# A four-layer graph network on one core: the nodes' chunk taken three turns ahead of the edges' chunk in three of its stages

## The chip, the cores and the metric

The kernel runs on one core of one Trainium2 chip. The metric is the time of one execution on the device in microseconds. The engines are called as in the profile: PE (TensorE, with PEld for its weight loads), DVE (VectorE), ACT (ScalarE), POOL (GpSimd) and SP (SyncE, which issues most of the transfers).

## What is computed

A graph of 100,000 nodes with 32 features and 50,000 edges, sorted by destination, goes through four layers. Every layer has the form below; `_Lk` gathers rows at the edges' sources, sums them over edges of one destination, and multiplies by small weights.

```python
edge_index = jnp.stack([src, dst])
h = jnp.maximum(_layernorm(x, axis=-1), 0.0)
x = x + _L0_gnn_ref(h, W, src, dst)                    # segment_sum(h[src], dst) @ W
h = jnp.maximum(_layernorm(x, axis=-1), 0.0)
x = x + _L1_gnn_ref(h, edge_attr, src, dst, ...)       # attention over the edges, then (h + g) @ W1 + b1
h = jnp.maximum(_layernorm(x, axis=-1), 0.0)
x = x + _L2_gnn_ref(h, edge_index, ...)                # two mean-aggregating layers, relu between them
h = jnp.maximum(_layernorm(x, axis=-1), 0.0)
x = x + _L3_gnn_ref(h, src, dst, W, bias)              # degree-normalised sum, relu
```

## The kernel before, in words

The nodes are cut into 49 chunks of 2048 and the edges into 49 chunks of 1024. The program is a row of stages, each a block that all engines enter and leave together: constants and index preparation; the gather of the destinations' own rows; layer zero (`layer0`); the two stages of layer one (logits, sums) with a softmax between them; the two halves of layer two (`layer2_first` and `layer2_second`, called 2a and 2b here, as the tiles' names `l2a_` and `l2b_`); and layer three. A stage writes tables in device memory (`t01`, `t2`, `t2b`, `t3`) from which the next stage gathers, so a stage starts only after the last store of the one before has landed; at its end SP waits for its stores (line 173).

**Two kinds of chunks.** Every node is computed with the nodes as if it had no incoming edge; a node that has some is computed with the edges, and that row is the one that counts. In layer zero, 2a and 2b each engine therefore works on two streams. For a chunk of edges POOL issues eight indirect transfers (`gather`, line 366, into a ring of four slots, `SLOTS`), DVE or ACT takes the gathered rows, PE turns them, DVE scans them twice with a carry from PE between the scans, PE projects, DVE and ACT normalise, and SP stores. A chunk of nodes is loaded by SP in one piece (ring of two), turned and projected on PE, added and normalised on DVE and ACT, and stored. It needs nothing of the edges' chunk of the same stage.

**The order is written out by hand.** `skewed(NC, depth)` yields turns 0 to NC + depth - 1. In turn t an engine's program holds, in a fixed order, the steps of several chunks: `turn.late(k)` is the chunk t - k, if there is one. So the first step of chunk t, the second step of chunk t - 1, and so on, alternate on each engine, and the edges' and the nodes' steps of one turn are interleaved. An engine carries out its program strictly in this order, waiting on semaphores (`wait_ge`); SP does too, so a store or load stands behind the wait of the one before it. POOL alone has no turns in these stages: it gathers chunk after chunk, and waits only for a slot of the ring (in layer zero `ring_free`, in 2a and 2b `rows_ready`, of the chunk four back). `LATEST` is 3 in layer zero and 2b and 2 in 2a. The biases stand in the kernel before already as three bfloat16 parts (`dve_bias_parts`, `pe_bias`, line 1231), and the diff does not touch them.

Lines of the steps. Both scans of the edges: 429 and 445, the carry between them: 439 and 440, the turning: 411 (rows and the edges' own rows). Layer zero, edges: 1061 takes the gathered rows, 1237 projects, 1129 adds, 373, 374, 380, 385, 390, 396 and 397 normalise, 1168 stores; nodes: 1072, 1103, 1079, 1097, 1121, the same normalising lines on 128x512, stores 1166 and 1175. Layer 2a, edges: 1661, 1744 and 1745 (hidden layer), 1706 (relu), 1735 (output rows), 1794, 1711, store 1828; nodes: 1769, 1723, 1777, 1702, 1757, 1803, 1716, stores 1831 and 1834. Layer 2b, edges: 1661, 1992, the normalising lines and 1967 to 1970, 1914, 1908, store 2023; nodes: the normalising lines on 128x512, 1947, 1911, 1931, 1904, 1977, 1981, stores 2015 and 2017.

Of the kernel before, what the change touches and what calls it, by code (L numbers as in the profile page):

```python
# [31 lines left out]
RING = 2  # L32
SLOTS = 4
FAR = 1.0e30
# [122 lines left out]


def skewed(NC, depth):

    for t in range(NC + depth):
        yield Turn(NC, t)
# [860 lines left out]
def layer0(k):  # L1023
# [3 lines left out]
    with ExitStack() as ctx:  # L1027
# [15 lines left out]
        LATEST = 3  # L1043

        with nc.Block() as block:
# [7 lines left out]
            @block.scalar  # L1053
            def _(act):
                for turn in skewed(NC, LATEST):
                    for c in turn.late(1):
                        act.wait_ge(*k.scanned.at(c.n + 1))
                        act.activation(k.sums0[:, bass.ds(c.n * SPAN, SPAN)], s.sums[:, c.place, :], ACT.Copy)
                    for c in turn.late(0):
                        act.wait_ge(*k.gathered[c.slot].at(c.slot_uses + 1))  # L1060
                        act.activation(rows[:].rearrange("p (q f) -> p q f", f=F), ring[:, c.slot, :, 0:F], ACT.Copy  # L1061
                                       ).then_inc(k.rows_ready.sem, 1)
                        act.activation(k.table_index[:, bass.ds(c.n * Q, Q)], ring[:, c.slot, :, F].bitcast(I32), ACT.Copy
                                       ).then_inc(k.ring_free.sem, 1)
# [4 lines left out]
                    for c in turn.late(0):  # L1069
# [7 lines left out]
                    for c in turn.late(0):  # L1077
                        act.wait_ge(*k.n_columns.at(c.n + 1))
                        act.activation(n_kept[:, c.place, :], n_columns[:], ACT.Copy).then_inc(k.n_columns_kept.sem, 1)

            @block.tensor
            def _(pe):
                for turn in skewed(NC, LATEST):
# [6 lines left out]
                    for c in turn.late(1):  # L1090
# [8 lines left out]
                    for c in turn.late(0):  # L1099
                        pe_carry(pe, k, s, c.n, s.last(c.place), carry)  # L1100
                        pe.wait_ge(*k.n_rows.at(c.n + 1))
                        for part in range(4):
                            last = pe.transpose(n_columns[:, part * P:(part + 1) * P],
                                                n_rows[:].rearrange("p n f -> p (n f)")[:, part * P:(part + 1) * P], k.ident[:])
                        last.then_inc(k.n_columns.sem, 1)

            @block.vector
            def _(dve):
# [6 lines left out]
                for turn in skewed(NC, LATEST):  # L1115
                    order.enter(dve)
                    for c in turn.late(2):
# [5 lines left out]
                                  tn[c.place])  # L1123
                        dve.wait_ge(*k.e_stored[c.place].at(c.uses + 1))
# [9 lines left out]
                    for c in turn.late(3):  # L1134
# [4 lines left out]
                    for c in turn.late(2):  # L1139
                        ln_variance(dve, k, k.n_ln, c.n, tn[c.place])  # L1140
# [5 lines left out]
            def _(sp):  # L1146
# [12 lines left out]
                for turn in skewed(NC, LATEST):  # L1159
                    for c in turn.late(0):  # L1160
# [3 lines left out]
                    for c in turn.late(2):  # L1164
                        sp.wait_ge(*k.n_ln.centred.at(c.n + 1))
                        sp.dma_start(node_rows(k.xa, c.n, k.NP), n_x[:, c.place, :]).then_inc(k.x_stored[c.place].sem, 16)
                        sp.wait_ge(*k.e_out.at(c.n + 1))
                        sp.dma_start(edge_rows(k.t01, k.NP, c.n), out[:, c.place, :, :].rearrange("p q f -> p (q f)")
                                     ).then_inc(k.e_stored[c.place].sem, 16)
                    for c in turn.late(3):  # L1170
# [494 lines left out]
def layer2_first(k):  # L1665
# [3 lines left out]
    with ExitStack() as ctx:  # L1669
# [18 lines left out]
        with nc.Block() as block:  # L1688
# [8 lines left out]
            def _(act):  # L1697
                for turn in skewed(NC, LATEST):
                    for c in turn.late(2):
# [8 lines left out]
                    for c in turn.late(2):  # L1708
# [3 lines left out]
                                       ACT.Copy).then_inc(k.e_out.sem, 1)  # L1712
                        act.wait_ge(*k.n_out.at(c.n + 1))
# [5 lines left out]
                    for c in turn.late(0):  # L1719
                        act.wait_ge(*k.e_columns.at(c.n + 1))  # L1720
                        act.activation(kept[:, c.place, :], turned, ACT.Copy).then_inc(k.e_columns_kept.sem, 1)
                        act.wait_ge(*k.n_columns.at(c.n + 1))
# [3 lines left out]
            def _(pe):  # L1726
                for turn in skewed(NC, LATEST):
# [23 lines left out]
                    for c in turn.late(2):  # L1751
# [9 lines left out]
                    for c in turn.late(0):  # L1761
                        pe_carry(pe, k, s, c.n, s.last(c.place), carry)
                        pe.wait_ge(*k.e_loaded[c.place].at(c.uses + 1))
                        pe_turn(pe, k, h2[:, c.place, :], turned).then_inc(k.e_columns.sem, 1)
                        pe.wait_ge(*k.h_loaded[c.place].at(c.uses + 1))
# [6 lines left out]
                    for c in turn.late(1):  # L1772
# [9 lines left out]
            def _(dve):  # L1782
# [4 lines left out]
                for turn in skewed(NC, LATEST):  # L1787
# [10 lines left out]
                    for c in turn.late(2):  # L1798
# [12 lines left out]
            def _(sp):  # L1811
# [4 lines left out]
                def fetch_h(c, place):  # L1816
                    sp.dma_start(n_h2[:, place, :], node_rows(k.t2, c, k.NP)).then_inc(k.h_loaded[place].sem, 16)
                    sp.dma_start(h2[:, place, :], edge_rows(k.t2, k.NP, c)).then_inc(k.e_loaded[place].sem, 16)

                for place in range(RING):  # L1820
                    sp.sem_inc(k.n_stored[place].sem, 16)
                    sp.sem_inc(k.e_stored[place].sem, 16)
                    fetch_h(place, place)
                    fetch_x(place, place)
                for turn in skewed(NC, LATEST):
                    for c in turn.late(2):
                        sp.wait_ge(*k.e_out.at(c.n + 1))
                        sp.dma_start(edge_rows(k.t2b, k.NP, c.n), out[:, c.place, :, :].rearrange("p q f -> p (q f)")
                                     ).then_inc(k.e_stored[c.place].sem, 16)
                        sp.wait_ge(*k.n_out.at(c.n + 1))  # L1830
# [5 lines left out]
                    for c in turn.late(0):  # L1836
                        if c.ahead:
                            sp.wait_ge(*k.n_columns.at(c.n + 1))
                            fetch_h(c.n + RING, c.place)
                    for c in turn.late(2):  # L1840
# [20 lines left out]
def layer2_second(k):  # L1861
# [3 lines left out]
    with ExitStack() as ctx:  # L1865
# [20 lines left out]
        with nc.Block() as block:  # L1886
# [8 lines left out]
            def _(act):  # L1895
                for turn in skewed(NC, LATEST):
                    for c in turn.late(2):
                        ln_root(act, k, k.e_ln, c.n, te[c.place])
                    for c in turn.late(1):
                        ln_root(act, k, k.n_ln, c.n, tn[c.place])  # L1900
                    for c in turn.late(2):
# [7 lines left out]
                    for c in turn.late(1):  # L1909
# [5 lines left out]
                    for c in turn.late(0):  # L1915
# [7 lines left out]
            def _(pe):  # L1923
                for turn in skewed(NC, LATEST):
                    for c in turn.late(2):
# [18 lines left out]
                    for c in turn.late(1):  # L1944
# [13 lines left out]
            def _(dve):  # L1958
# [4 lines left out]
                for turn in skewed(NC, LATEST):  # L1963
# [10 lines left out]
                    for c in turn.late(2):  # L1974
# [8 lines left out]
                    for c in turn.late(1):  # L1983
                        ln_scale(dve, k, k.n_ln, c.n, NODE_COLS, tn[c.place], n_h3[:]).then_inc(k.n_rows.sem, 1)
                    for c in turn.late(0):
                        dve_scan_alone(dve, k, s, c.n, columns)
                        dve.wait_ge(*k.x_loaded[c.slot].at(c.slot_uses + 1))
# [7 lines left out]
                    for c in turn.late(0):  # L1995
                        dve_scan(dve, k, c.n, columns, carry, s.sums[:, c.place, :])
                        ln_variance(dve, k, k.n_ln, c.n, tn[c.place])
# [5 lines left out]
            def _(sp):  # L2003
# [8 lines left out]
                for turn in skewed(NC, LATEST):  # L2012
                    for c in turn.late(2):
# [185 lines left out]
```

## Time and profile before

| | |
|---|---|
| median of 3 runs | 3990.22 us (3979.54 to 3993.91) |
| the profiled execution's own time | 3991.16 us |
| its span, first to last instruction | 3989.4 us |
| busy: POOL, DVE, PE, PEld, ACT | 73%, 53%, 53%, 38%, 20% |
| mean granted clock of PE | 0.667 of full speed |

The profile's page gives the busy time of each engine and its course over 40 slices of the span. A view by line groups equal instructions and says what ended the idle time of their engine before them. The timeline lists instructions with start and duration, and in square brackets the idle time of the engine before one and what released it; "x2" merges neighbours. "POOLq" or "PEq" there is an engine's sequencer at the border between two stages, "issue" a pause without a wait.

### The profile page before, as it was taken

To read this page: it belongs to the slowest core of one execution; us is meant where nothing else is said; L and a number is where in the kernel's file an instruction comes from. 1 tells how busy PE (TensorE), PEld (TensorE's weight loads), DVE (VectorE), ACT (ScalarE), POOL (GpSimd) and SP (SyncE) were. 2 spreads that over 40 slices of the span, in tenths; PEclk is the share of its full clock that TensorE was granted. 3 is DMA by queue.
4 is the path that set the end of the run, shared out by engine and by line. 5 is a ranking of instruction groups with operands and counts; after the bars stand their busy time and mean duration, and the time that the engine had idled before them with its cause. 6 is when DMAs were issued, how large, how long until landed. Compare 5 with 4: busy or idle time off the path is not lost. (4 is left out here: it accounts for less than half of the span.)

```text
span 3989.4 us, 32485 instructions
## 1 busy us (share of the span) xinstructions
PE 2100.7 (53%) x9590; PEld 1530.9 (38%) x9590; DVE 2132.7 (53%) x5051; ACT 814.2 (20%) x2047; POOL 2897.3 (73%) x2945
## 2 busy tenths in 40 slices
PE   1990006666588888367699986666652111111111
PEld 0220004444466767366466664555541111111111
DVE  4997817777766666699433333888861111111111
ACT  0001203333223222122233332333320000000000
POOL 5777777777577777188777775777757777777777
PEclk9995555555578788666799997666665555555555
DMA  4003514444422222122244443333320000000000
GB/s 109 14 14 105 160 44 125 128 130 133 124 53 64 61 66 61 36 80 80 86 142 146 144 143 94 104 102 102 103 87 17 16 17 18 18 18 17 19 19 13
DMA packets 252822, 300.57 MB, mean 75 GB/s; under 512 B 63116, under 2 KB 151590, under 8 KB 252620
## 3 DMA queue, kind: packets, MB, share of 16 engines
q1 hardware_dynamic: 164834, 254.84, 20.2%
q0 software_dynamic: 87808, 43.64, 8.0%
q8 instruction: 76, 1.25, 0.1%
q14 instruction: 104, 0.85, 0.1%
HBM read 164.65 MB, written 135.88 MB: 75 GB/s over the span
## 5 line engine op out<-in xcount | busy, mean ns | idle before, releaser
L366 POOL DMA_INDIRECT dest_ring<-x,dst_index x392 | 407.5, 1040 | 155.2 <-issue 118.8
L366 POOL DMA_INDIRECT l1a_ring<-table,table_index x392 | 393.8, 1004 | 143.2 <-issue 119.2
L366 POOL DMA_INDIRECT l2b_ring<-table2b,table_index x392 | 382.1, 975 | 147.7 <-issue 119.1
L2064 POOL DMA_INDIRECT out<-l_out,store_rows x392 | 392.0, 1000 | 119.4 <-issue 119.4
L366 POOL DMA_INDIRECT l_ring<-table,table_index x392 | 373.2, 952 | 143.3 <-issue 119.1
L366 POOL DMA_INDIRECT l_ring<-table,src_index x392 | 381.2, 972 | 126.1 <-issue 119.2
L366 POOL DMA_INDIRECT l2a_ring<-table,table_index x392 | 373.0, 952 | 122.5 <-issue 119.2
L429 DVE TENSOR_TENSOR_SCAN l_alone<-same,bank 128x256 f32<-128x256 bf16 x98 | 66.9, 683 | 672.7 <-PE bank L411 672.7
L411 PE MATMUL bank<-ident,l_ring 128*128 128x128 f32 x98 | 33.7, 448 | 716.8 <-DMA l_ring<-table,table_index 716.8
L411 PEld LDWEIGHTS bank<-ident,l_ring 128*128 128x128 f32 x98 | 14.2, 204 | 731.1 <-DMA l_ring<-table,table_index 731.1
L411 PE MATMUL bank<-ident,l_rows 128*128 128x128 f32 x98 | 33.7, 447 | 455.3 <-ACT l_rows L1061 455.3
L411 PEld LDWEIGHTS bank<-ident,l_rows 128*128 128x128 f32 x98 | 14.2, 204 | 469.5 <-ACT l_rows L1061 469.5
L929 DVE TENSOR_SCALAR dest_hot_lo<-dest_iota_lo,dest_lo 128x784 bf16<-128x784 f16 x392 | 168.4, 430 | 0.0
L1661 DVE TENSOR_TENSOR l2a_rows<-l2a_ring,inv_deg 128x256 f32<-128x256 f32 x49 | 20.9, 426 | 223.8 <-DMA l2a_ring<-table,table_index 223.8
L978 PE MATMUL bank<-dest_hot_lo,dest_hot_hi 128*128 128x392 bf16 x392 | 133.8, 341 | 5.0
L1316 PE MATMUL bank<-attn_parts,l1a_hidden 128*128 128x4 f32 x784 | 124.3, 291 | 17.7 <-ACT l1a_hidden L1294 17.3
L1316 PEld LDWEIGHTS bank<-attn_parts,l1a_hidden 128*128 128x128 f32 x784 | 121.4, 244 | 26.7 <-ACT l1a_hidden L1294 26.6
L979 PE MATMUL bank<-dest_hot_lo,dest_hot_hi 128*128 128x392 bf16 x392 | 129.7, 331 | 0.0
L1543 POOL TENSOR_TENSOR l1b_ln_inv<-l1b_var,l1b_power 128x8 f32<-128x8 f32 x49 | 80.3, 1638 | 53.0 <-DVE l1b_var L1626 50.3
L1777 PE MATMUL bank<-l2a_n_kept,w1r 128*128 128x512 f32 x196 | 100.1, 634 | 26.9 <-ACT l2a_n_out L1716 26.9
L445 DVE TENSOR_TENSOR_SCAN l_sums<-same,bank 128x256 f32<-128x256 bf16 x98 | 73.6, 751 | 69.8 <-PE bank L440 69.8
L1757 PE MATMUL bank<-w2lr,l2a_n_hidden 128*128 128x128 f32 x784 | 102.3, 284 | 0.0
(356 smaller groups left out, 6397.4 us busy)
## 6 DMA issues: line engine op xcount, KB each, us to landing
table<-dest_table SPq DMA_DIRECT2D x49, 264.0 KB, 3.3
l_n_h<-table SPq DMA_DIRECT2D x49, 264.0 KB, 3.1
dest_xin<-x SPq DMA_DIRECT2D x49, 256.0 KB, 3.0
l_n_x<-x SPq DMA_DIRECT2D x49, 256.0 KB, 4.0
nodes_after<-l_n_x SPq DMA_DIRECT2D x49, 256.0 KB
table<-l_n_out SPq DMA_DIRECT2D x49, 256.0 KB, 3.0
l1a_attr<-edge_attr SPq DMA_DIRECT2D x49, 256.0 KB, 3.3
edge_gaps<-l1a_gap SPq DMA_DIRECT2D x49, 256.0 KB
```

The source lines that it names most:

```text
L366: pool.indirect_dma_start(out=ring[:, slot, q, :], out_offset=None, in_=table, in_offset=bass.IndirectOffsetOnAxis(ap=index[:, n * Q + q:n ...
L411: last = pe.transpose(columns[:, h * P:(h + 1) * P], rows[:, h * P:(h + 1) * P], k.ident[:])
L429: dve.tensor_tensor_scan(t.alone[:], flat(k.same[:, bass.ds(c, 1), 0:SPAN]), columns, 0.0, ALU.mult, ALU.add).then_inc(k.scanned_alone.sem, 1)
L445: dve.tensor_tensor_scan(sums, flat(k.same[:, bass.ds(c, 1), 0:SPAN]), columns, carry, ALU.mult, ALU.add).then_inc(k.scanned.sem, 1)
L929: dve.tensor_scalar(hot_lo[:, q, :], iota_lo[:], lo[:, at], None, ALU.is_equal).then_inc(k.onehot.sem, 1)
L978: pe.matmul(counts[0], hot_hi[:, q, :], hot_lo[:, q, 0:half], start=False, stop=False)
L979: pe.matmul(counts[1], hot_hi[:, q, :], hot_lo[:, q, half:JN], start=False, stop=False).then_inc(k.counted.sem, 1)
L1316: last = pe.matmul(logit[:, h * Q + j * 4:h * Q + j * 4 + 4], hidden[:, m.place, part, j * SPAN + h * P:j * SPAN + (h + 1) * P], k.attn_pa ...
L1543: pool.tensor_tensor(t[c.place].inv, var[:, c.place, :], power[:], ALU.pow).then_inc(k.e_ln.rooted.sem, 1)
L1757: last = pe.matmul(n_rows[part // 2][:, (part % 2 * 2 + j) * P:(part % 2 * 2 + j + 1) * P], n_hidden[:, c.place, j, part * P:(part + 1) * ...
L1777: last = pe.matmul(n_hid[j][:], k.w1r[:, j * P:(j + 1) * P], n_kept[:, c.place, :], start=True, stop=True)
L2064: pool.indirect_dma_start(out=d["out"], out_offset=bass.IndirectOffsetOnAxis(ap=k.store_rows[:, c.n, q:q + 1], axis=0), in_=out[:, c.slot, ...
```

## The change

A constant `LEAD = 3` and a method `Turn.nodes(by)` are added, and `skewed` can begin at turn -LEAD. In layer zero, 2a and 2b every engine's loop begins three turns earlier, and each `late(k)` that worked on a chunk of nodes becomes `nodes(k)`: the nodes' chunk t + 3 - k where it was t - k. The order of the steps within a turn stays, the number of all instructions too. Loops that held steps of both kinds under one `late` are split. In 2a the load of the edges' own rows gets its own function and waits for the edges' turning instead of the nodes'. POOL's programs, the other stages and all arithmetic are untouched. The core of the diff; the hunks left out replace `late` by `nodes` in the same way on ACT, PE, DVE and SP.

```diff
+LEAD = 3
...
+    def nodes(self, by=0):
+
+        return self.late(by - LEAD)
+
+
+def skewed(NC, depth, lead=0):
+
+    for t in range(-lead, NC + depth):
         yield Turn(NC, t)
...
-                for turn in skewed(NC, LATEST):
+                for turn in skewed(NC, LATEST, LEAD):
                     order.enter(dve)
-                    for c in turn.late(2):
+                    for c in turn.nodes(2):
 
                         dve.wait_ge(*k.n_loaded[c.place].at(c.uses + 1))
                         dve.wait_ge(*k.n_projected.at(c.n + 1))
                         order.settle(dve.tensor_tensor(n_x[:, c.place, :], n_x[:, c.place, :], n_projected[:], ALU.add))
                         ln_centre(dve, k, k.n_ln, n_x[:, c.place, :].rearrange("p (n f) -> p n f", f=F), NODE_COLS,
                                   tn[c.place])
+                    for c in turn.late(2):
                         dve.wait_ge(*k.e_stored[c.place].at(c.uses + 1))
                         ln_scale(dve, k, k.e_ln, c.n, Q, te[c.place], out[:, c.place, :, 0:F]).then_inc(k.e_out.sem, 1)
...
-                    for c in turn.late(3):
+                    for c in turn.nodes(3):
                         dve.wait_ge(*k.n_stored[c.place].at(c.uses + 1))
                         ln_scale(dve, k, k.n_ln, c.n, NODE_COLS, tn[c.place], n_out[:, c.place, :, :]).then_inc(k.n_out.sem, 1)
...
                 def fetch_h(c, place):
                     sp.dma_start(n_h2[:, place, :], node_rows(k.t2, c, k.NP)).then_inc(k.h_loaded[place].sem, 16)
+
+                def fetch_e(c, place):
                     sp.dma_start(h2[:, place, :], edge_rows(k.t2, k.NP, c)).then_inc(k.e_loaded[place].sem, 16)
...
                     for c in turn.late(0):
                         if c.ahead:
+                            sp.wait_ge(*k.e_columns.at(c.n + 1))
+                            fetch_e(c.n + RING, c.place)
+                    for c in turn.nodes(0):
+                        if c.ahead:
                             sp.wait_ge(*k.n_columns.at(c.n + 1))
                             fetch_h(c.n + RING, c.place)
```

## Rows read from the trace of the kernel before

**Rows 1.** The page: span, and busy time, share and instructions of each engine

```profile
span 3989.4 us, 32485 instructions
...
PE 2100.7 (53%) x9590; PEld 1530.9 (38%) x9590; DVE 2132.7 (53%) x5051; ACT 814.2 (20%) x2047; POOL 2897.3 (73%) x2945
```

**Rows 2.** Two stretches (layer one's logits, 2a): length, PE, PEld, DVE, ACT, POOL, PEclk

```profile
1094.40:1607.50 513.10, 437.11 (x2200) 354.46 (x2200) 338.34 (x777) 148.58 (x429) 393.76 (x392) 0.80 0.27 63
1931.30:2423.60 492.30, 431.50 (x2381) 301.28 (x2382) 157.69 (x378) 172.96 (x373) 373.02 (x392) 0.96 0.46 139
```

**Rows 3.** Groups by line: POOL's gathers in layer zero, 2a, 2b: busy, mean, idle before

```profile
L366 POOL DMA_INDIRECT l2b_ring<-table2b,table_index x392 | 382.1, 975 | 147.7 <-issue 119.1 <-POOLq L1688 28.5
L366 POOL DMA_INDIRECT l_ring<-table,src_index x392 | 381.2, 972 | 126.1 <-issue 119.2 <-POOLq L870 6.9
L366 POOL DMA_INDIRECT l2a_ring<-table,table_index x392 | 373.0, 952 | 122.5 <-issue 119.2 <-POOLq L1535 3.3
```

**Rows 4.** Timeline, end of layer zero: start, duration, engine, line, tiles [idle before]

```profile
1078.12 0.75 DVE L445 TENSOR_TENSOR_SCAN l_sums<-same,bank 128x256 f32<-128x256 bf16 x1 [0.24 <-PE bank L440]
...
1085.47 0.30 ACT L390 ACTIVATE l_lne_dev<-l_lne_var,eps 128x8 f32<-128x8 f32 x1 [1.40 <-DVE l_lne_var L385]
...
1087.81 0.43 DVE L397 SCALAR_TENSOR_TENSOR l_out<-l_lne_centred,l_lne_inv 128x256 f32<-128x256 f32 x1
...
1089.15 2.34 SPq L1175 DMA_DIRECT2D table<-l_n_out  x2
...
1094.40 0.94 POOL L366 DMA_INDIRECT l1a_ring<-table,table_index  x1 [24.03 <-POOLq L1045]
```

**Rows 5.** Timeline, end of layer 2a

```profile
2417.67 0.44 PE L411 MATMUL bank<-ident,l2a_rows 128*128 128x128 f32 x2 [0.90 <-DVE l2a_rows L1661]
...
2427.45 0.44 PE L411 MATMUL bank<-ident,l2a_rows 128*128 128x128 f32 x2
...
2428.17 0.68 DVE L429 TENSOR_TENSOR_SCAN l2a_alone<-same,bank 128x256 f32<-128x256 bf16 x1
...
2430.24 0.28 PE L439 MATMUL bank<-l2a_alone,l2a_carry 128*128 128x1 f32 x2
...
2430.61 0.42 PE L411 MATMUL bank<-ident,l2a_h 128*128 128x128 f32 x2
...
2433.93 0.38 PE L1231 MATMUL bank<-b_parts,ones 3*128 3x512 bf16 x1
...
2437.17 0.69 ACT L1706 ACTIVATE l2a_hidden<-bank,columns 128x512 f32<-128x512 f32 x1 [1.87 <-PE bank L1745]
...
2443.22 0.39 PE L1231 MATMUL bank<-b_parts,ones 3*128 3x512 bf16 x1
...
2445.60 0.32 SPq L1828 DMA_DIRECT2D table2b<-l2a_out  x1
...
2452.06 0.94 POOL L366 DMA_INDIRECT l2b_ring<-table2b,table_index  x1 [28.53 <-POOLq L1688]
```

**Rows 6.** Timeline, end of layer 2b

```profile
2945.01 0.44 PE L411 MATMUL bank<-ident,l2b_rows 128*128 128x128 f32 x2 [2.60 <-DVE l2b_rows L1661]
...
2956.63 0.69 PE L411 MATMUL bank<-ident,l2b_rows 128*128 128x128 f32 x2 [3.98 <-DVE l2b_rows L1661]
...
2964.06 0.30 ACT L390 ACTIVATE l2b_lne_dev<-l2b_lne_var,eps 128x8 f32<-128x8 f32 x1 [0.84 <-DVE l2b_lne_var L385]
...
2964.83 0.43 DVE L1970 SCALAR_TENSOR_TENSOR l2b_h<-l2b_lne_centred,l2b_lne_inv 128x256 f32<-128x256 f32 x1
...
2972.05 0.64 PE L411 MATMUL bank<-ident,l2b_h 128*128 128x128 f32 x2
...
2973.89 0.92 SPq L2023 DMA_DIRECT2D table<-l2b_out  x2
...
2977.54 0.94 POOL L366 DMA_INDIRECT l_ring<-table,table_index  x1 [24.20 <-ACTq L2052]
```

**Rows 7.** Timeline, start of layer 2a: the first gathered rows are taken

```profile
1942.65 0.45 DVE L1661 TENSOR_TENSOR l2a_rows<-l2a_ring,inv_deg 128x256 f32<-128x256 f32 x1 [11.42 <-DMA l2a_ring<-table,table_index]
```

More of the change, by code:

```diff
@@ L1076, in _ @@
                         ln_square(act, k, k.e_ln, c.n, te[c.place])
-                    for c in turn.late(0):
+                    for c in turn.nodes(0):
                         act.wait_ge(*k.n_columns.at(c.n + 1))
@@ L1082, in _ @@
             def _(pe):
[L1083 removed]
+                for turn in skewed(NC, LATEST, LEAD):
                     for c in turn.late(1):
@@ L1089, in _ @@
                         pe_turn(pe, k, rows, columns).then_inc(k.columns_ready.sem, 1)
-                    for c in turn.late(1):
+                    for c in turn.nodes(1):
                         pe.wait_ge(*k.n_columns_kept.at(c.n + 1))
@@ L1133, in _ @@
                         dve_scan_alone(dve, k, s, c.n, columns)
-                    for c in turn.late(3):
+                    for c in turn.nodes(3):
                         dve.wait_ge(*k.n_stored[c.place].at(c.uses + 1))
@@ L1138, in _ @@
                         dve_scan(dve, k, c.n, columns, carry, s.sums[:, c.place, :])
-                    for c in turn.late(2):
+                    for c in turn.nodes(2):
                         ln_variance(dve, k, k.n_ln, c.n, tn[c.place])
@@ L1158, in _ @@
                     fetch_x(place, place)
-                for turn in skewed(NC, LATEST):
-                    for c in turn.late(0):
+                for turn in skewed(NC, LATEST, LEAD):
+                    for c in turn.nodes(0):
                         if c.ahead:
@@ L1169, in _ @@
                                      ).then_inc(k.e_stored[c.place].sem, 16)
-                    for c in turn.late(3):
+                    for c in turn.nodes(3):
                         if c.ahead:
@@ L1750, in _ @@
                         pe_turn(pe, k, rows, columns).then_inc(k.columns_ready.sem, 1)
-                    for c in turn.late(2):
+                    for c in turn.nodes(2):
                         pe.wait_ge(*k.n_hidden_kept.at(c.n + 1))
@@ L1771, in _ @@
                         last.then_inc(k.n_columns.sem, 1)
-                    for c in turn.late(1):
+                    for c in turn.nodes(1):
                         if not c.first:
@@ L1797, in _ @@
                         dve_scan_alone(dve, k, s, c.n, columns)
-                    for c in turn.late(2):
+                    for c in turn.nodes(2):
                         dve.wait_ge(*k.n_loaded[c.place].at(c.uses + 1))
@@ L1943, in _ @@
                         pe_project(pe, kept[:, c.place, :], k.w3, e_rows).then_inc(k.e_projected.sem, 1)
-                    for c in turn.late(1):
+                    for c in turn.nodes(1):
                         pe.wait_ge(*k.n_rows.at(c.n + 1))
@@ L1973, in _ @@
                         dve_average(dve, k, c, ring, rows)
-                    for c in turn.late(2):
+                    for c in turn.nodes(2):
                         dve.wait_ge(*k.n_out.at(c.n + 1))
```

53 lines of the change are left out of this document (30 added, 23 removed).

## The prediction

> **What bounds the kernel now.** I read the page first. POOL is the busiest engine, 2897.3 of a span of 3989.4 us [rows 1]. The groups by line say with what: in layer zero, 2a and 2b it issues 392 gathers each, of 952 to 975 ns, and before each it pauses 0.3 us (119.2 us over 392) for "issue", which is a wait for nobody. The only other idle time is that at the border between two stages [rows 3]. So POOL never waited for a free slot of its ring: in these three stages it runs from the first gather to the last without a stop, and no work of another engine that fits beside it costs anything. In 2a the gathers take (373.0 + 119.2)/49 = 10.04 us for a chunk.
>
> What is left is the time in which POOL has nothing to issue: after its last gather of a stage the other engines finish the last chunk, the stores land, and only then the next stage begins. The three POOL rows at the borders give it: 24.03 us behind layer zero, 28.53 behind 2a, 24.20 behind 2b [rows 4, 5, 6]. Together 76.8 us, 1.9% of the span. In these tails nodes and edges still share the engines, though only the edges had to wait for the last gather.
>
> **The change, part by part.**
>
> *Steady turns.* A turn that holds both kinds runs the same steps in the same order, with another chunk of nodes. The instructions are as many as before. I cost it at nothing, because POOL covers it; were that cover gone, 46 turns would each cost what a turn is longer than its gathers. The cover is thin in 2a: PE went from one turning of rows to the next in 9.78 us (2417.67 to 2427.45), the second time without a wait [rows 5], against 10.04 us of gathers. That is 0.26 us to spare.
>
> *Head.* Three turns with nodes alone now stand in front of the first edges on PE, DVE, ACT and SP. The gathers do not stand behind them: POOL has its own program, and four slots hold 4 x 10.04 = 40.2 us of issue. In 2a the first rows were taken at 1942.65, 11.3 us after the stage's first gather at 1931.3 [rows 2, 7]. Three lead turns can cost at most three full turns, 29.3 us, well inside 40.2; so POOL does not stop. The edges may start late by between 0 and 29.3 - 11.3 = 18 us; I take the middle, 9 us, since a lead turn holds half a turn's work at most. A lag is worked off in layer zero and 2b, whose turns have more room, and in 2a at 0.26 us a turn, 46 x 0.26 = 12 us, and then in the last turns, which have no nodes. So the last chunk is met on time: cost 0, bounds 0 and 18 - 12 = 6 us in 2a.
>
> *The split loads in 2a.* SP issues the same transfers; the edges' own rows are now asked for one wait earlier within the turn. Nothing waited on them: 0.
>
> *The tails.* The nodes' last step of chunk 48 comes at turn 48 in layer zero and at turn 47 in 2a and 2b. So the tail holds edges alone. I follow the last chunk through each, with durations from before, and end with the border: the last issue of a store in layer zero ended at 1091.49 (1089.15 + 2.34), and POOL started at 1094.40, 2.91 us later [rows 4].
>
> Layer zero. The second scan of chunk 48 stays where it was and ends at 1078.87 [rows 4], because what stands before it on DVE is the edges' own. Then come, for chunk 47, variance, root, reciprocal and scaling, and for chunk 48 three passes over 128x256 (sum, total, centring), square, variance, root, reciprocal, scaling: eight passes at 0.41 to 0.43, two roots at 0.30, two reciprocals at 0.20 (pass and root in [rows 4]), with six handovers between engines at 0.05 to 0.1 us. That makes 4.4 + 0.4, so scaled rows at 1083.7 where it was 1088.2; store issued until 1084.1, POOL at 1087.0 for 1094.4. **Saved 7.4 us.** In between stood 128x512 passes of the nodes, and after it two stores of nodes.
>
> Layer 2a. The first scan of chunk 48 ends at 2428.85. The carry waited until 2430.24 for PE, which was in the nodes' matmuls. It and the turning of the edges' own rows take until 2431.03, 0.79 us; without nodes they end at 2429.7. Output rows of chunk 47 and hidden layer of 48 take 3.24 us (2433.93 to 2437.17): 2432.95. Relu 0.69: 2433.65. Output rows of 48 to the issue of its store take 2.38 us (2443.22 to 2445.60): 2436.05, issued by 2436.4, POOL at 2439.3 for 2452.06 [rows 5]. **Saved 12.7 us.**
>
> Layer 2b. Rows of chunk 48 are turned from 2956.63 in 0.69; scan 0.68; three passes for chunk 47 (1.3); second scan 0.75, behind which stands the variance of 47 (0.4): 2960.5. Root to the end of scaling 1.20 (2964.06 to 2965.26): 2961.7. Three passes for chunk 48, square, variance: 2963.9; root to scaling again 1.20: 2965.1. From the turning of these rows to the last store's issue 2.76 (2972.05 to 2974.81): 2967.9; from there to POOL 2.73: 2970.6 for 2977.54 [rows 6]. **Saved 6.9 us.**
>
> *Sum.* 7.4 + 12.7 + 6.9 = 27.0 us. The profiled execution took 3991.16 us, 0.94 above the median of the three runs shown. 3991.2 - 27.0 = 3964.2; I say **3964 us**, 0.66% under the median of 3990.22.
>
> *What I can't price from a row.* The gathers' own duration differs between stages: 382.1 us in 2b, 373.0 in 2a [rows 3]. If the nodes' new place moves whatever stretches them, a stage's gathers may shift by up to that difference, 9 us either way. I take 0, for the instructions beside the gathers are the same ones in the same order.
>
> **The rivals.**
>
> *PE runs slowly in the tail of 2a.* With the nodes gone PE waits for the last rows. In 2b the two matmuls that turn the rows took 0.44 us after an idle of 2.60 us and 0.69 after 3.98 [rows 6], a ratio of 1.57. Applied to PE's share of 2a's tail (0.44 + 0.79 + 3.24 + about 1.5 = 6.0 us) that costs 3.4 us: 3967.6 us. For it: light turns before the last rows. Against it: PE in 2a ran at 0.96 of full speed [rows 2], and the last turn before still fills it to within some 2.5 us of the last rows. The Trainium skill, page "TensorE: Matmul & The Clock Gate", section "HAM oscillation — how this bites in real kernels", warns of just this, that waits of TensorE between bursts put it back to the lower clock. By that rule the sum would be this rival's; the two rows of 2b agree that it happens.
>
> *The lag of 2a's head stays.* If a turn of 2a has no room in fact, the edges are still 9 us behind at the end, and the tail grows by as much: 3973 us, within 0.5%; with 18 us of lag 3982. For it: the 0.26 us rest on one pair of rows, and the turn before had PE waiting 0.90 us. Against it: the turns 46 and 47 lose node work, which alone gives back several microseconds.
>
> *The turn of 2a becomes the bound.* Should PE in 2a get a lower clock throughout, as the 0.80 of layer one's logits [rows 2], a turn would take 9.78 x 0.96/0.80 = 11.7 us, 1.7 more than the gathers, over 46 turns 77 us: 3991 + 77 - 27 = 4041 us, slower. It decides from a turn of 10.04 + 27/46 = 10.6 us on, a clock under 0.88. For it: the lead turns feed PE thinly at the start. Against it: from turn 0 on PE's work is as dense as before, and a lag makes it denser.
>
> *The change doesn't do what it says.* Of the two halves of its name the diff holds one: the bias parts stand in both kernels, so that half moves nothing. The nodes' lead is real, in three stages.
>
> **How the numbers follow.** A measurement of this kernel can tell about 0.5% from no change, some 20 us. Forecast 0.53; slow PE in the tail 0.16; lag that stays 0.19; 2a bound by PE 0.06; gathers stretched so that less than 20 us is left 0.06. The first two and nothing else are faster by more than 0.5%: 0.69. Lag and stretched gathers are within it: 0.25. Slower: 0.06. The range takes the gathers' 9 us, and the runs' own spread of 11 us below the median, on the low side: 3950. On the high side it takes in the lag: 3981. Left out are the slower case and the far ends.
>
> **What the profile afterwards should show.** POOL's border rows at about 16.6, 15.8 and 17.3 us for 24.0, 28.5 and 24.2; gathers with no idle time but "issue" and the border; in the tails no instruction of the nodes except layer zero's last scaling and store; the first edges' rows of 2a taken some 9 us later than the gather allows, the last ones on time. Wrong would be: a wait of POOL on a slot; a border of 2a over 20 us; a granted clock in 2a well below 0.96; gathers of another mean duration.

## The result, and the profile after it

The changed kernel takes 3966.83 us, the median of four runs (3959.97 to 3971.35), beside 3991.73 for the kernel before: a ratio of 0.9942, interval 0.9917 to 0.9968. The ratio is that of the means: 0.58%, or 23.0 us, and by its interval 13 to 33 us; the medians lie 24.9 us apart. Forecast were 3964 us. The profiled execution, shown here, is the 3959.97, the lowest of the four; its span is 3958.2 us, 31.2 under the one before.

POOL's groups by line show where that went. Columns as in [rows 3].

```profile
L371 POOL DMA_INDIRECT l1a_ring<-table,table_index x392 | 385.8, 984 | 135.1 <-issue 119.2 <-POOLq L1050 15.9
L371 POOL DMA_INDIRECT l2b_ring<-table2b,table_index x392 | 385.5, 983 | 137.3 <-issue 119.2 <-POOLq L1696 18.2
L371 POOL DMA_INDIRECT l_ring<-table,src_index x392 | 380.6, 971 | 126.1 <-issue 119.2 <-POOLq L875 6.9
L371 POOL DMA_INDIRECT l_ring<-table,table_index x392 | 373.7, 953 | 136.7 <-issue 119.1 <-ACTq L2073 17.6
L371 POOL DMA_INDIRECT l2a_ring<-table,table_index x392 | 372.2, 949 | 122.5 <-issue 118.6 <-POOLq L1543 3.3 <-DVE l2a_rows L1669 0.6
```

The last figure of the first, second and fourth row is the border behind layer zero, 2a and 2b: 15.9, 18.2 and 17.6 us, for 24.03, 28.53 and 24.20 [rows 4, 5, 6]. That is 76.8 us shortened to 51.7 (15.95 + 18.18 + 17.61 by the timelines): 25.0. As before, nothing else stops POOL: the 0.6 put down to DVE in the last row is two of the usual pauses of 0.3 under another name, since 118.6 + 0.6 is the usual 119.2. The other 6 us of the 31.2 are the gathers' own time. Layer one's logits, which the change doesn't touch, took 8.0 us less: 385.8 us in this execution, 393.8 in the kernel before, 386.4 to 394.7 in the eight experiments that leave that stage alone. Behind a layer zero with the lead it was 385.8 to 392.1 us in seven profiles, behind one without 391.9 to 394.7 in three; so how much of the 8.0 is luck of this execution, the fastest of four, and how much comes with the change stays open. Against that, 2b's gathers went from 382.1 to 385.5 us.

The end of layer zero, timeline:

```profile
1076.63 0.75 DVE L450 TENSOR_TENSOR_SCAN l_sums<-same,bank 128x256 f32<-128x256 bf16 x1 [0.23 <-PE bank L445]
...
1081.61 0.43 DVE L402 SCALAR_TENSOR_TENSOR l_out<-l_lne_centred,l_lne_inv 128x256 f32<-128x256 f32 x1
...
1085.06 0.94 POOL L371 DMA_INDIRECT l1a_ring<-table,table_index  x1 [15.95 <-POOLq L1050]
```

From the second scan to the last scaling it takes 4.98 us where it took 9.69 (1087.81 - 1078.12, [rows 4]); no 128x512 pass of the nodes lies between them any more.

The end of 2a, timeline. The tail is short as forecast in its instructions, and slow:

```profile
2407.95 0.42 DVE L1669 TENSOR_TENSOR l2a_rows<-l2a_ring,inv_deg 128x256 f32<-128x256 f32 x1 [6.16 <-DMA l2a_ring<-table,table_index]
2408.43 0.44 PE L416 MATMUL bank<-ident,l2a_rows 128*128 128x128 f32 x2 [4.28 <-DVE l2a_rows L1669]
...
2409.88 0.59 PE L444 MATMUL bank<-l2a_alone,l2a_carry 128*128 128x1 f32 x2 [1.01 <-DVE l2a_alone L434]
...
2411.89 2.08 PE L1745 MATMUL bank<-w2lr,l2a_hidden 128*128 128x128 f32 x8
2413.76 1.06 PE L1754 MATMUL bank<-l2a_sums,w1l 128*128 128x256 f32 x2
...
2416.24 0.59 PE L1755 MATMUL bank<-l2a_kept,w1r 128*128 128x256 f32 x2
...
2418.28 1.16 PE L1745 MATMUL bank<-w2lr,l2a_hidden 128*128 128x128 f32 x8
...
2423.28 0.94 POOL L371 DMA_INDIRECT l2b_ring<-table2b,table_index  x1 [18.18 <-POOLq L1696]
```

PE has waited 4.28 us for the rows and turns them in 0.44 us, the duration of the higher clock. What follows runs at half speed: 0.59 us for the carry's first pair where it took 0.28 [rows 5], 2.08 us for the eight matmuls of the output rows that take 1.16 six microseconds later. By 2416.24 the higher clock is back. The granted clock (third figure from the right) shows it too:

```profile
2405.00:2409.00 4.00, 0.44 (x2) 1.00 0.10 8
2409.00:2413.00 4.00, 3.12 (x12) 0.54 0.10 33
```

Longer windows give the clock by stretch (the last three numbers: PEclk, DMA share, GB/s): the body of 2a, its tail, and 2b.

```profile
2200.00:2405.10 205.10, 188.09 (x1056) 134.43 (x1055) 69.00 (x164) 75.23 (x165) 155.39 (x164) 0.98 0.47 140
2405.10:2423.30 18.20, 8.86 (x34) 6.57 (x34) 3.95 (x9) 2.11 (x5) 0.02 (x1) 0.80 0.09 23
2423.30:2927.90 504.60, 339.47 (x1340) 279.41 (x1340) 412.02 (x912) 173.09 (x429) 385.45 (x392) 0.50 0.37 101
```

2a's body keeps its full clock, and only its tail falls. 2b runs at half speed from end to end (a mean of 0.65 in the kernel before), which PE's 339.5 us of 504.6 can bear.

The start of 2a, timeline:

```profile
1922.57 0.94 POOL L371 DMA_INDIRECT l2a_ring<-table,table_index  x1 [0.30 <-issue]
...
1930.24 0.42 DVE L1669 TENSOR_TENSOR l2a_rows<-l2a_ring,inv_deg 128x256 f32<-128x256 f32 x1
...
1948.27 0.40 DVE L1669 TENSOR_TENSOR l2a_rows<-l2a_ring,inv_deg 128x256 f32<-128x256 f32 x1
1957.72 0.40 DVE L1669 TENSOR_TENSOR l2a_rows<-l2a_ring,inv_deg 128x256 f32<-128x256 f32 x1
1967.18 0.40 DVE L1669 TENSOR_TENSOR l2a_rows<-l2a_ring,inv_deg 128x256 f32<-128x256 f32 x1
```

The first rows are taken 6.7 us after their last gather ended (1923.51). From the third on a turn lasts 9.46 us, and the gathers bring a chunk every 9.99 (the last gathers of chunks 2 and 3 start at 1942.54 and 1952.53), so the edges catch up 0.5 us a turn. The wait behind the last gather is down to 1.5 us at chunk 8; from then on it is the DMA's.

### The profile page after: what moved, and what is told of

Same layout as the page of the kernel before. It is cut to its first block and busy times, and to the rows that moved or that the text cites. A ratio compares the mean times of both kernels' runs of the same rounds, so it can differ in the third digit from the quotient of the medians.

```text
span 3958.2 us, 32484 instructions
## 1 busy us (share of the span) xinstructions
PE 2114.6 (53%) x9590; PEld 1548.1 (39%) x9590; DVE 2134.2 (54%) x5051; ACT 813.6 (21%) x2047; POOL 2891.2 (73%) x2945
## 5 line engine op out<-in xcount | busy, mean ns | idle before, releaser
L371 POOL DMA_INDIRECT l2b_ring<-table2b,table_index x392 | 385.5, 983 | 137.3 <-issue 119.2
L371 POOL DMA_INDIRECT l1a_ring<-table,table_index x392 | 385.8, 984 | 135.1 <-issue 119.2
L371 POOL DMA_INDIRECT l_ring<-table,src_index x392 | 380.6, 971 | 126.1 <-issue 119.2
L371 POOL DMA_INDIRECT l2a_ring<-table,table_index x392 | 372.2, 949 | 122.5 <-issue 118.6
L1109 PE MATMUL bank<-ident,l_n_rows 128*128 128x128 f32 x196 | 53.1, 426 | 263.7 <-ACT l_n_rows L1077 263.7
L1109 PEld LDWEIGHTS bank<-ident,l_n_rows 128*128 128x128 f32 x196 | 43.6, 259 | 263.8 <-ACT l_n_rows L1077 263.8
L1324 PE MATMUL bank<-attn_parts,l1a_hidden 128*128 128x4 f32 x784 | 120.9, 286 | 17.3 <-ACT l1a_hidden L1302 17.3
L1788 PE MATMUL bank<-l2a_n_kept,w1r 128*128 128x512 f32 x196 | 100.5, 637 | 24.9 <-ACT l2a_n_out L1725 24.9
```

Of the source, the lines that this page charges most:

```text
L371: pool.indirect_dma_start(out=ring[:, slot, q, :], out_offset=None, in_=table, in_offset=bass.IndirectOffsetOnAxis(ap=index[:, n * Q + q:n ...
L1109: last = pe.transpose(n_columns[:, part * P:(part + 1) * P], n_rows[:].rearrange("p n f -> p (n f)")[:, part * P:(part + 1) * P], k.ident[:])
L1324: last = pe.matmul(logit[:, h * Q + j * 4:h * Q + j * 4 + 4], hidden[:, m.place, part, j * SPAN + h * P:j * SPAN + (h + 1) * P], k.attn_pa ...
L1788: last = pe.matmul(n_hid[j][:], k.w1r[:, j * P:(j + 1) * P], n_kept[:, c.place, :], start=True, stop=True)
```

## The experiments

**One stage at a time.** Each turn object holds its own lead, and only one of the three stages gets one.

```diff
-    def __init__(self, NC, at):
-        self.NC, self.at = NC, at
+    def __init__(self, NC, at, lead):
+        self.NC, self.at, self.lead = NC, at, lead
...
-        return self.late(by - LEAD)
+        return self.late(by - self.lead)
```

> The nodes' lead in layer zero alone; 2a and 2b run in the changed code with a lead of 0. Theory (only the three tails count, and each counts alone): the border behind layer zero about 16 us, those behind 2a and 2b back at about 28.5 and 24.2; the time 8.1 us under the kernel before, ratio about 0.998. Rival (the gain comes from another place, or the stages help each other): the three borders' shortening does not fall apart by stage, for instance 2a's or 2b's border also gets shorter, or the time falls by much more than 8 us or not at all while the border shortens.

> The nodes' lead in 2a alone. Theory: the border behind 2a about 18.2 us, those behind layer zero and 2b at 24.0 and 24.2; the time 10.3 us under the kernel before, ratio about 0.9974. In the tail of 2a the last hidden layer's and output rows' matmuls run partly at the lower clock, as in the changed kernel. Rival: as for layer zero alone; a rival for the slow tail (the thinner stage before it lowers the clock, not the tail itself): the tail's matmuls run at full speed here.

> The nodes' lead in 2b alone. Theory: the border behind 2b about 17.6 us, those behind layer zero and 2a at 24.0 and 28.5; the time 6.6 us under the kernel before, ratio about 0.9983. The granted clock in 2b falls from 0.65 to about 0.50 if it is the lead in 2b itself that takes it down, and stays at 0.65 if it is what happened in 2a before it. Rival: as for layer zero alone.

Ratios: layer zero 0.9982 (0.9972 to 0.9992), 2a 0.9971 (0.9962 to 0.9981), 2b 0.9999 (0.9989 to 1.0009). The borders fell apart by stage as the theory has it: 16.1, 17.9 and 17.6 us in the stage with the lead, 23.7 to 28.7 in the others. In the run with 2a alone the tail is slow too (2.08 us for the eight matmuls), so it takes no lead in the stages ahead. The first two times agree with the theory (7 and 12 us by the ratios, for 8.1 and 10.3), and the third does not: 6.6 us were gained at 2b's border and 0.4 came out, 4.4 at most by the interval. POOL's groups of the run with the lead in 2b alone say why:

```profile
L373 POOL DMA_INDIRECT l2b_ring<-table2b,table_index x392 | 387.2, 988 | 147.8 <-issue 119.2 <-POOLq L1698 28.6
...
L373 POOL DMA_INDIRECT l_ring<-table,table_index x392 | 373.1, 952 | 136.8 <-issue 119.1 <-ACTq L2075 17.6
```

2b's gathers took 387.2 us, against 382.1 in the kernel before and 383.1 and 383.6 in the two runs without a lead there. Some 4 us of the 6.6 are given back in the gathers themselves. On the clock both expectations missed: 2b's clock changed level within the stage in each of the three runs, with and without a lead in 2b (with it alone, 0.50 from 2500 to 2700 us and 0.67 from 2800 to 2900), and what sets it there stays open.

**The clock in 2a's tail.** PE multiplies something that nobody reads while it would be idle.

```diff
+                        if c.n == NC - 1:
+                            for _ in range(4):
+                                pe.matmul(n_columns[:], k.w1r[:, 0:P], n_kept[:, c.place, :], start=True, stop=True)
                         pe.wait_ge(*k.rows_ready.at(c.n + 1))
                         pe_turn(pe, k, rows, columns).then_inc(k.columns_ready.sem, 1)
+                        if c.n == NC - 1:
+                            pe.matmul(n_columns[:], k.w1r[:, 0:P], n_kept[:, c.place, :], start=True, stop=True)
```

> The changed kernel with five idle-time matmuls of 128x512 in the tail of 2a: four before the last rows are there and one behind their turning, into a bank that nobody reads any more. Theory (2a's border missed the forecast 15.8 us because PE, idle for 4.3 us before the last rows, ran the tail at the lower clock): the eight matmuls of the last output rows of chunk 47 take about 1.2 us for 2.08, the hidden layer's pairs 0.59 for 1.06, the carry's 0.3 for 0.6, and the border falls from 18.2 to about 15.8 us. Rival (the 2.4 us are lost elsewhere, such as in a handover or in the stores' landing): the border stays at 18.2 us, whatever the clock does.

The same stretch of that run's timeline, PE and then POOL:

```profile
2412.87 0.44 PE L416 MATMUL bank<-ident,l2a_rows 128*128 128x128 f32 x2 [0.69 <-DVE l2a_rows L1669]
...
2414.32 0.38 PE L444 MATMUL bank<-l2a_alone,l2a_carry 128*128 128x1 f32 x2 [0.15 <-DVE l2a_alone L434]
...
2415.45 1.16 PE L1745 MATMUL bank<-w2lr,l2a_hidden 128*128 128x128 f32 x8
...
2424.79 0.94 POOL L371 DMA_INDIRECT l2b_ring<-table2b,table_index  x1 [15.07 <-POOLq L1696]
```

The granted clock of that run, second window as above:

```profile
2409.00:2413.00 4.00, 3.31 (x9) 1.00 0.12 13
```

The theory holds: the clock stays at 1.00, the eight matmuls take 1.16 us for 2.08 and the carry's first pair 0.38 for 0.59, and the border is 15.07 us for 18.18. The lower clock cost 3.1 us; as that border was 17.6 to 18.4 us in the other profiles with a lead of three or eight turns in 2a and nothing added there, 2.4 to 3.3 is as close as it can be said. The time, 0.9947 (0.9929 to 0.9965), can't show 3 us; the border can.

**The size of the lead.** `LEAD = 1` and `LEAD = 8`.

> A lead of one turn in all three stages in place of three. Theory (a tail is as long as the nodes' last steps still standing between the edges' make it): with one turn of lead the nodes' last step falls into turn 50 in layer zero and 49 in 2a and 2b, still behind the last gather; borders between those of before and after: about 20 to 22 us behind layer zero, 21 to 24 behind 2a, 19 to 21 behind 2b, together 60 to 67 for 51.7; the time 8 to 15 us over the changed kernel. Rival (any lead does): borders as with three turns.

> A lead of eight turns in all three stages. Theory (the head costs nothing only as long as the four slots, 40.2 us of issue, cover it): a turn of nodes alone takes some 5 us in layer zero, 6 in 2a, 7 in 2b, so the first edges' rows are taken about 42, 50 and 58 us after the stage's first gather; POOL stands still on a slot for about 2, 10 and 18 us, 30 in all (15 to 45), put down to whoever frees the slot; the borders stay at 16, 18 and 17.6 us. The time about 30 us over the changed kernel, near the kernel before. Rival (the head is hidden whatever the lead): POOL's idle time is issue and borders alone, time as changed.

With one turn the borders are 20.2, 20.9 and 20.9 us, 62.0 together, and the ratio 0.9964 (0.9953 to 0.9974): between the two kernels, as the theory has it. With eight the ratio is 1.0050 (1.0034 to 1.0066), some 43 us over the changed kernel for the 30 expected. Of POOL's groups:

```profile
L371 POOL DMA_INDIRECT l2b_ring<-table2b,table_index x392 | 387.3, 988 | 147.5 <-issue 118.8 <-POOLq L1696 18.4 <-DVE l2b_rows L1669 10.2
L371 POOL DMA_INDIRECT l_ring<-table,src_index x392 | 379.8, 969 | 132.2 <-issue 118.6 <-POOLq L875 6.9 <-ACT table_index L1068 6.7
L371 POOL DMA_INDIRECT l2a_ring<-table,table_index x392 | 374.1, 954 | 143.1 <-issue 118.3 <-DVE l2a_rows L1669 21.5 <-POOLq L1543 3.3
```

POOL now waits for a slot: 21.5 us in 2a, 10.2 in 2b, 6.7 in layer zero, 38.4 for the 30 expected, with the shares otherwise than said. In 2a the first rows are taken 59.4 us after the stage's first gather, not 50. Borders are as with three turns. So the head is free only while the four slots cover it.

**How much room a turn of 2a has.**

```diff
                             pe.wait_ge(*k.n_columns_kept.at(c.n))
+                            for _ in range(2):
+                                pe.matmul(n_columns[:], k.w1r[:, 0:P], n_kept[:, 1 - c.place, :], start=True, stop=True)
```

> The changed kernel with two more matmuls of 128x512 a turn in 2a (about 0.9 us each at the higher clock), into a bank and from values that change nothing. The prediction's step (a turn of PE in 2a takes 9.78 us against 10.04 of gathers, 0.26 to spare): 1.8 us more a turn make PE the bound, 46 x 1.54 = about 70 us more in 2a, with POOL waiting on a slot. Rival (the 0.26 us were read off a turn in which PE waited for others; DVE waited for gathers in 40 of the 49 turns, 165.8 us in all, so a turn has some 3 us to spare): 2a stays at 495 us, no wait of POOL on a slot, time as changed.

Neither: the ratio is 0.9985 (0.9974 to 0.9996). POOL never waits for a slot, yet the border behind 2a is 33.4 us:

```profile
1963.53 0.40 DVE L1669 TENSOR_TENSOR l2a_rows<-l2a_ring,inv_deg 128x256 f32<-128x256 f32 x1
1973.89 0.42 DVE L1669 TENSOR_TENSOR l2a_rows<-l2a_ring,inv_deg 128x256 f32<-128x256 f32 x1
...
2419.37 0.40 DVE L1669 TENSOR_TENSOR l2a_rows<-l2a_ring,inv_deg 128x256 f32<-128x256 f32 x1
...
2442.72 0.95 POOL L371 DMA_INDIRECT l2b_ring<-table2b,table_index  x1 [33.42 <-POOLq L1696]
```

From chunk 3 to chunk 47 a turn takes (2419.37 - 1963.53)/44 = 10.36 us. It lags 0.3 us more with each chunk, and the slots take that up until the stage ends; then the tail pays for all of it, 15 us. And 1.8 us of matmuls lengthened the turn by 0.9 (from 9.46). The windows, PE alone, say why; the first is a turn of the changed kernel, the second the 44 turns of this run:

```profile
1957.72:1967.18 9.46, 8.91 (x51) 1.00 0.52 153
1963.53:2419.37 455.84, 455.02 (x2419) 1.00 0.47 139
```

PE had 0.55 us of idle time in a turn, and the added work filled it; now it has none and sets the turn, as the expectation's theory said, but the excess over the gathers is 0.3 us and not 1.54.

**What stretches the gathers.** A gather that nothing disturbs takes 0.944 us. By the timelines, the 392 of 2b exceed that by 12.1 us in all in the kernel before, and nearly all of it lies on gathers that start inside one of two DVE passes with both operands in SBUF: 7.1 us in the pass that takes the edges' rows (l2b_rows, 128x256), 4.6 us in the one that makes the last result (n_final, 128x512). In the changed kernel the excess is 15.4 us: 5.6 in the rows' pass, 7.6 in n_final, 2.4 in three other passes of that kind. A gather in the rows' pass, kernel before:

```profile
2503.85 0.42 DVE L1661 TENSOR_TENSOR l2b_rows<-l2b_ring,inv_deg 128x256 f32<-128x256 f32 x1 [1.14 <-DMA l2b_ring<-table2b,table_index]
2503.93 1.16 POOL L366 DMA_INDIRECT l2b_ring<-table2b,table_index  x1 [0.30 <-issue]
```

Two in n_final, changed kernel:

```profile
2435.66 0.69 DVE L2000 SCALAR_TENSOR_TENSOR l2b_n_final<-l2b_n_biased,l2b_n_x 128x512 f32<-128x512 f32 x1
2435.76 1.42 POOL L371 DMA_INDIRECT l2b_ring<-table2b,table_index  x1 [0.30 <-issue]
...
2467.69 0.69 DVE L2000 SCALAR_TENSOR_TENSOR l2b_n_final<-l2b_n_biased,l2b_n_x 128x512 f32<-128x512 f32 x1
2468.17 1.03 POOL L371 DMA_INDIRECT l2b_ring<-table2b,table_index  x1 [0.30 <-issue]
```

Both of these start inside the pass, one 0.10 us after its start, one 0.48, and both end 0.83 to 0.82 us after its end (2436.35 to 2437.18; 2468.38 to 2469.20). They stand until the pass is over. The sooner a gather starts in a pass, the more it loses. In the kernel before 3 gathers started in the first 0.3 us of n_final, 7 and 6 in the two runs without a lead in 2b; in the changed kernel 12, with the lead in 2b alone 18. So the lead shifted the nodes' passes against the gathers.

The next run moves an operand to PSUM in 2b and in layer one's logits (where of the 23.7 us of excess in the kernel before 10.1 lie on gathers that start in the first scan and 7.5 on those in the second), the one after it an operand of the pass ahead, too.

```diff
-        ends = sb("ends", [P, SPAN])
+        ends = k.bank[7][:, 0:SPAN]
...
-        n_biased = sb("n_biased", [P, NODE_COLS, F])
+        n_biased = k.bank[6][:].rearrange("p (n f) -> p n f", f=F)
```

> The changed kernel with two intermediate results in PSUM in place of SBUF: the biased node rows of 2b (read by the pass that makes the last result, 128x512) and the group ends of layer one's logits (read by both scans, 128x256). In 2b nearly all of the gathers' excess over 0.944 us lies on gathers that run beside that 128x512 pass, in layer one's logits beside the first scan; both read two whole operands from SBUF. Theory (such a pass holds POOL up): 2b's 392 gathers fall from 385.5 to about 374 us (370 is the floor, 392 x 0.944), layer one's logits from 386 to 394 to about 380; the time 15 to 22 us under the changed kernel. Rival (the stretch comes from the stores or from another pass that happens to lie beside it): the gathers stay as they are, within 4 us a stage.

The second run adds:

```diff
                             pe.wait_ge(*k.n_out.at(c.n))
+                            pe.wait_ge(*k.n_hidden.at(c.n))
...
-                        dve.tensor_tensor(n_biased[:], n_out[:, c.place, :].rearrange("p (n f) -> p n f", f=F),
+                        dve.tensor_tensor(n_biased[:], n_rows[:].rearrange("p (n f) -> p n f", f=F),
```

> As the run with both intermediate results in PSUM, and 2b's biased rows are now also made from the projection in PSUM, not from its copy in SBUF, so that neither of the two 128x512 passes reads two operands of SBUF in full (the bias is still read from SBUF, repeated). In that run 2b's gathers kept an excess of 10 us, most of it beside the pass that makes the biased rows. Theory: 2b's 392 gathers fall from 380.8 to about 375 us, layer one's logits stay near 378; the time about 5 us under that run. Rival (what is left comes from the rows' own pass, from stores, or from the head's crowding, where the gathers of chunks 1 and 2 took 8.0 and 8.7 us for 7.5): 2b's stay at 379 or more.

Layer one's logits took 378.1 and 381.0 us, 2b 380.8 and 378.4; the times are 0.9899 (0.9871 to 0.9928) and 0.9893 (0.9873 to 0.9913) of the kernel before. By the ratios the first lies some 17 us under the changed kernel, within what was expected; the second's further gain is too small to tell. The theory holds for layer one's logits in full and for 2b in part: 374 and 375 were expected there. Both expectations put nearly all of 2b's excess down to the nodes' passes; the rows' own pass stands in the second as a rival, and was the larger part, though that rival's 379 us were not reached. Of the 8.4 us left in the second run 5.3 lie on gathers that start in the rows' pass, 3.1 in the scalings of the edges and the nodes, all passes that still have two operands in SBUF. The second run's timeline:

```profile
2426.99 0.69 DVE L2001 SCALAR_TENSOR_TENSOR l2b_n_final<-bank,l2b_n_x 128x512 f32<-128x512 f32 x1
2427.12 0.94 POOL L371 DMA_INDIRECT l2b_ring<-table2b,table_index  x1 [0.30 <-issue]
...
2427.88 0.69 DVE L402 SCALAR_TENSOR_TENSOR l2b_n_h<-l2b_lnn_centred,l2b_lnn_inv 128x512 f32<-128x512 f32 x1
...
2428.37 1.02 POOL L371 DMA_INDIRECT l2b_ring<-table2b,table_index  x1 [0.31 <-issue]
```

A gather that starts 0.13 us into n_final, now with one operand in PSUM, takes 0.94 us; the next one starts inside the scaling of the nodes, still with two operands in SBUF, and ends 0.82 us after it. The pass takes 0.69 us with either operand. Over all, the gathers that start in n_final take 1.11 us on average in the changed kernel (45 gathers) and 0.94 here (48). The Trainium skill, page "SBUF — State Buffer", section "SBUF: two separate sides", states such a lock: of a VectorE operation with two inputs in SBUF and a GpSimd operation that reads SBUF, whichever starts first holds the ports that the two share for the whole instruction. The gathers that start inside a pass agree with it (a gather's row numbers lie in SBUF); the other half, a pass held for a whole gather, does not show: the 37 passes of n_final that begin while a gather runs take 0.69 to 0.70 us, as the others do.

**All of it together.** First the added matmuls in all three tails (two in front of layer zero's last rows, three in front of 2b's, edited as in 2a), then these with the PSUM operands.

> The five matmuls in the tail of 2a as before, and in the tails of layer zero and 2b two and three matmuls of 128x512 in front of the last rows, where PE is idle for 4.6 and 5.9 us; these two stages run at half of full speed throughout. Theory A (work in the idle time brings the clock up there too): the turning of the last rows takes 0.44 us for 0.69, the carry's pairs 0.65 for 1.15, a projection some 0.7 for 1.22; borders of about 14.8 us behind layer zero (15.95) and 15.6 behind 2b (17.6), 2a's at 15.1. Theory B (a few matmuls don't lift a stage that has run at half speed): these two borders stay as they are or grow by up to 0.6 us, where the added matmuls still run when the rows come.

> The changed kernel with all of it: PSUM operands in layer one's logits and in 2b, and added matmuls in the three tails. Theory: the parts add up, gathers of 2b about 375 and of layer one's logits about 378 us, 2a's border 15.1; the time about 3 us under the run with PSUM operands alone if only 2a's tail gains, 6 if all three do; near 3937 to 3943 us on a chip where the kernel before takes 3985 to 3992. Rival: PE's added work in the tails moves the clock of the stages behind them and takes it back.

The tails of layer zero and 2b gained little: 15.9 us and 17.2 (16.8 in the second run), 2a 15.2 in both. For layer zero theory B holds, for 2b neither theory in full. Layer zero and then 2b, on PE in the first run:

```profile
1065.96 3.62 PE L1095 MATMUL bank<-l_n_kept,w1r 128*128 128x512 f32 x4
1070.75 0.44 PE L416 MATMUL bank<-ident,l_rows 128*128 128x128 f32 x2 [1.17 <-ACT l_rows L1066]
1074.18 0.58 PE L444 MATMUL bank<-l_alone,l_carry 128*128 128x1 f32 x2 [2.99 <-DVE l_alone L434]
...
2928.39 0.44 PE L416 MATMUL bank<-ident,l2b_rows 128*128 128x128 f32 x2 [1.29 <-DVE l2b_rows L1672]
...
2929.61 0.38 PE L444 MATMUL bank<-l2b_alone,l2b_carry 128*128 128x1 f32 x2 [0.33 <-DVE l2b_alone L434]
2929.85 0.57 PE L445 MATMUL bank<-l2b_sums,l2b_carry 128*128 128x1 f32 x2
```

The added work does bring the clock up: in both stages the rows are turned at the higher one. In layer zero the carry comes after 2.99 us of idle time and runs at the lower one. In 2b the first pair of the carry is still fast, and the second is slow although PE was hardly idle between (0.33 us); so the wait alone does not explain the fall, and what ends the higher clock there stays open. With the added matmuls alone the ratio is 0.9934 (0.9909 to 0.9959); all together give 3936.7 us, 0.9885 (0.9868 to 0.9902), the lowest here: about 23 us below the changed kernel by the ratios, (0.9942 - 0.9885) x 3990. Gathers 378.4 us in 2b, for about 375 expected, and 380.5 in layer one's logits for about 378: the parts add up to what each gave in its own run, and nothing is taken back.

## Why the prediction was right, point by point

- **The bound.** Right: in these three stages POOL, apart from its pauses, is idle at the borders alone, and each border counts by itself.
- **Steady turns at nothing.** Right in time, but the 0.26 us to spare were read off one pair of rows. A turn has 0.5 us to spare (9.46 for 9.99), and PE 0.55 more within it: 1.8 us of matmuls cost 0.9. The rival of a turn bound by PE had its sum right: at 10.36 us a turn, 0.3 over the gathers, the added work took 15 us of the 27, paid at the border; by the rival's 10.6 it would have taken all.
- **Head and lag.** Covered, as said. The first rows came 16.5 us after the stage's first gather for 11.3, a lag of 5 us where 9 was taken, and it was gone after eight chunks, not after all of them. Eight turns of lead show the cover's end.
- **The tails.** Layer zero 15.95 us for 16.6 forecast, 2b 17.61 for 17.3. **2a is the term that was mis-sized**: 18.18 for 15.8. The rival of a slow PE came true there, priced at 3.4 us and measured at 3.1. The tail's PE durations were taken from a tail that the nodes kept busy; the change removed them. With the clock kept up the border is 15.07, so the rest of the term was 0.7 us too long, which hid a part of the miss. The Trainium skill, page "TensorE: Matmul & The Clock Gate", section "HAM oscillation — how this bites in real kernels", says that a long wait of TensorE between bursts puts it back to the lower clock. The fall behind the wait of 4.28 us agrees, though the first matmuls behind it, the rows' turning, still took 0.44 us.
- **The gathers' own time.** Taken as 0 within 9 us either way; 2b's took 384.8 to 387.2 us in five profiles with three turns of lead in 2b and its operands in SBUF, for 382.1 to 383.6 in three without, so it lost some 3. Another mean duration of the gathers was named there as a sign of being wrong, and for 2b it came. The reason given for 0, the same instructions in the same order, was the weak one: the order was kept, the place in time against POOL was not, and a gather feels where a DVE pass lies.
- **The sum.** 25.0 us of borders for 27.0, less some 3 in 2b's gathers: 22. Measured are 23.0 by the means, with an interval of 13 to 33. The borders are shown in the traces; that the time came out within 3 us of the forecast is in part luck, for 2.0 us at the borders and the loss in 2b were missed, and other stages vary by as much.
- **Half of the name is no change.** The bias parts are in both kernels; of the 31.2 us between the two profiles the borders give 25.0, and the gathers' own time the rest.

## What to carry to other kernels

Where one engine issues without a stop and stands only at the borders between stages, a stage is shortened by moving whatever doesn't depend on its last input out of its tail, as far ahead as the buffers at its head cover, and no further. Price such a tail with the durations that it will have once it is empty: TensorE, which then begins to wait, may fall to half its clock, 3.1 us here. And work that moves in time against POOL's DMAs is not free because it keeps its order; look at which DVE passes read two operands from SBUF while POOL issues, and give one of them a PSUM operand.

## What the hardware did that I had not expected

- PE's first matmuls behind 4.28 us of idle time ran at the higher clock (0.44 us); those 1.5 us later ran at the lower one (0.59 for 0.28; a granted clock of 0.54), with 1.01 us of idle time in between.
- All 45 gathers that start in n_final in the changed kernel end 0.81 to 0.83 us after that pass, wherever in it they started: 0.94 us become up to 1.42. With one operand in PSUM they take 0.94. A gather that starts with such a pass, almost at the same time, is not held, and the pass is: at 2918.91 the rows' pass took 0.50 us for 0.42, and the gather that started 0.04 us into it 0.95. Operands moved to PSUM gave back 7.1 us in 2b (385.5 to 378.4), more than the lead's 6.6 at 2b's border.
- A stage can fall 15 us behind without one wait of POOL; the slots hide it until the border.
